# Query and key stacks of an attention layer built through DRAM, with the engines' orders relaid

**Profiler page.** One profiled execution on the slowest core, in us unless ns is written; L12 is line 12 of the kernel. 1 busy time (PEld: TensorE's weight loads), 2 busy tenths in 40 slices (PEclk: granted clock), 3 DMA queues, 4 the chain that ended last, 5 costly groups with the idle time before them and its releaser, 6 DMA issues.

```text
span 1150.3 us, 24481 instructions
## 1 busy us (share of the span) xinstructions
PE 993.6 (86%) x6556; PEld 848.0 (74%) x6556; DVE 748.2 (65%) x2331; ACT 754.5 (66%) x1795; POOL 636.2 (55%) x630
## 2 busy tenths in 40 slices
PE   4468788899898989899898999898998999889864
PEld 3358678788787878788787878787887878777752
DVE  4363648686675858586776768486866757675432
ACT  1261575868587786768586877868685878777331
POOL 2480453755655665766556656667666566654122
PEclk9995899999999999999999999999999999999986
DMA  4568354563736454554638364545647374541110
GB/s 141 120 198 242 107 133 130 145 187 115 216 96 162 148 136 137 141 165 126 203 101 217 93 169 134 139 133 137 191 120 208 101 177 133 149 152 37 54 49 9
DMA packets 162426, 159.62 MB, mean 139 GB/s; under 512 B 22284, under 2 KB 155316, under 8 KB 162388
## 3 DMA queue, kind: packets, MB, share of 16 engines
q1 hardware_dynamic: 162388, 159.17, 48.6%
HBM read 121.27 MB, written 4.24 MB: 109 GB/s over the span
## 4 chain that ended last, share of the span: by engine, by line
PE 27%; ACT 19%; issue 17%; DVE 13%; SPq 10%; POOL 6%; DMA 6%; DVEq 1%; ACTq 0%; POOLq 0%
SPq L385 10%; PE mid_ps L540 7%; PE mid_ps L677 6%; ACT probs L840 4%; ACT L813 4%; ACT L840 3%; PE pt_ps L535 3%; PE ctx_ps L624 3%; ACT hT L813 3%; DMA k_pad<-k_lo 3%; POOL bias L1232 2%; DVE xn L1092 2%; ACT z L813 2%; DMA x_in<-in_x 1%; DVE probsT L1064 1%
## 5 line engine op out<-in xcount | busy, mean ns | idle before, releaser
L1232 POOL TENSOR_TENSOR bias<-bias,mask_add 128x512 f32<-128x512 f32 x256 | 327.0, 1299 | 33.3 <-DMA bias<-in_fside 29.9
L840 ACT ACTIVATE probs<-bias,nmax 128x256 f32<-128x256 f32 x512 | 255.0, 500 | 83.5 <-DVE nmax L1052 82.2
L1052 DVE CUSTOM_DVE_ANT_0 bias<-sc_ps,bias 128x256 f32<-128x256 f32 x512 | 193.8, 418 | 89.2 <-PE sc_ps L598 83.8
L1064 DVE COPY probsT<-pt_ps 128x512 f32<-128x512 f32 x256 | 175.4, 685 | 83.6 <-PE pt_ps L535 82.7
L598 PE MATMUL sc_ps<-k_pad,q_stack 128*128 128x256 f32 x512 | 125.5, 333 | 59.9 <-DMA k_pad<-k_lo 54.4
L535 PE MATMUL pt_ps<-ident,probs 128*128 128x128 f32 x1024 | 159.0, 279 | 7.5 <-DVE probsT L1064 6.0
L535 PEld LDWEIGHTS pt_ps<-ident,probs 128*128 128x128 f32 x1024 | 124.2, 144 | 29.4 <-ACT probs L840 7.1
L540 PE MATMUL mid_ps<-x3T,wi 128*128 128x256 f32 x512 | 134.6, 410 | 2.7 <-ACT x3T L813 2.0
L598 PEld LDWEIGHTS sc_ps<-k_pad,q_stack 128*128 128x128 f32 x512 | 82.5, 197 | 66.5 <-issue 51.8
L813 ACT ACT_TABLE_LOAD x95 | 121.9, 1283 | 9.5 <-DVE u L1180 7.0
L677 PE MATMUL mid_ps<-w,hT 128*128 128x256 f32 x512 | 119.5, 382 | 3.1 <-ACT hT L813 2.2
(11 more groups left out here) (183 smaller groups left out, 2018.5 us busy)
## 6 DMA issues: line engine op xcount, KB each, us to landing
bias<-in_fside SPq DMA_DIRECT2D x128, 512.0 KB, 4.6
wi<-in_Wi SPq DMA_DIRECT2D x16, 1024.0 KB, 6.2
woe<-in_Woe SPq DMA_DIRECT2D x16, 1024.0 KB, 8.3
q_stack<-q_hi SPq DMA_DIRECT2D x64, 128.0 KB, 3.2
q_stack<-q_lo SPq DMA_DIRECT2D x64, 128.0 KB, 3.8
k_pad<-k_hi SPq DMA_DIRECT2D x128, 64.0 KB, 3.5
k_pad<-k_lo SPq DMA_DIRECT2D x128, 64.0 KB, 3.1
x_in<-in_x SPq DMA_DIRECT2D x16, 256.0 KB, 3.4
```

The costliest lines, as they stand in the source:

```text
L840: act.activation(probs[:, h % 4, t, :], bias[:, h // 2 % RING, h % 2, t, :], ACT.Exp, bias=nmax[:, h % 4, t:t + 1], scale=-1.0, accum_out= ...
L1052: dve.tensor_tensor_reduce(b, sc_ps[h % 2][:, t, :], b, -1.0, BIG, ALU.add, ALU.min, nmax[:, h % 4, t:t + 1]).then_inc(s["maxed"], 1)
L1064: dve.tensor_copy(probsT[:, slot % (2 * QUADS)], pt_ps[:]).then_inc(s["turned_sb"], 1)
L1232: pool.tensor_tensor(b, b, mask_add[:], ALU.add).then_inc(s["masked"], 1)
```

**Starting point.**

- three executions, median: 1146.54 us
- profiled execution, its time: 1151.88 us
- its span, mean granted TensorE clock: 1150.3 us, 0.956
- busy: PE, PEld, DVE, ACT, POOL: 993.6, 848.0, 748.2, 754.5, 636.2 us
- DMA: bytes, share of 16 engines' span: 159.17 MB, 48.6%

**Reference program.**

```python
x = _ln(src) * (1.0 + scale) + shift                       # per batch: 256 x 256
q = (x @ Wq + bq).reshape(B, S, 16, 16).transpose(0, 2, 1, 3)
k = (x @ Wk + bk).reshape(B, S, 16, 16).transpose(0, 2, 1, 3)
v = (x @ Wv + bv).reshape(B, S, 16, 16).transpose(0, 2, 1, 3)
scores = jnp.einsum('bhqd,bhkd->bhqk', q / math.sqrt(16), k) + attention_bias
probs = softmax(where(src_mask, -inf, scores))             # 16 heads of 256 x 256
x = x + (einsum('bhqk,bhkd->bhqd', probs, v) ... @ Wo + bo)
x = x + _gelu2((_ln(x) * g2 + beta2) @ W1 + b1) @ W2 + b2
# expert: gelu(x @ Wi[id] + bi[id]) @ Wo[id], residual, norm
# conditioned layer: two matrix norms, each with silu(scale * norm + shift) and a 256 x 256 product
# adapter: down, gelu, expert[id], up, residual, norm
```

**Modification.** Each part of q and k is now written by one DMA to a scratch in DRAM (`q_out`, `k_out`) and read back into the stacks by five DMAs for each half (`stack0`, `stack1`). The rows of the stacks are reordered, so that the source of a row is one stretch of 4 heads in DRAM, and the high and low part of q (and of k) share a tile. `stack1` moves into the iteration of its batch, and the stages of all engines are given new slots.

```diff
--- before.py
+++ after.py
@@ -45,98 +45,98 @@
 
 SCHEDULE = {
     "SP": [
-        ["l_xin", "l_wi", "l_bias"],
-        ["l_cols", "l_ep"],
-        ["l_bias"],
-        ["w_end"],
-        ["l_bias", "l_l3"],
-        ["l_mask"],
-        ["l_bias"],
-        ["w_bias", "l_bo"],
+        ["w_end", "w_bias", "l_xin", "l_rows", "l_wi", "l_cols2", "l_bias"],
+        ["l_cols"],
+        ["l_bias", "l_mask", "stack1", "w_mid"],
+        ["l_bo", "l_ep", "l_l3"],
         ["l_bias"],
         [],
-        ["l_bias", "l_cols2"],
-        ["stack0", "w_mid"],
-        ["l_bias", "l_woe", "stack1", "l_rows"],
+        ["l_bias", "q_out"],
+        ["k_out"],
+        ["l_bias"],
+        ["stack0"],
+        ["l_bias"],
         [],
         ["l_bias"],
-        ["l_out"],
+        [],
+        ["l_bias", "l_woe", "l_out"],
+        [],
     ],
     "PE": [
-        ["next", "pv2", "pv3", "rb", "turn"],
-        ["next", "h0", "turn", "wo", "h1"],
-        ["turn", "h2", "next"],
-        ["next", "h3", "tr2", "turn"],
-        ["next", "trp", "pv0", "f0", "f1", "turn"],
-        ["next", "f2", "turn", "q"],
-        ["next", "tr4", "turn", "f3"],
-        ["next", "k", "turn"],
-        ["next", "st1", "g0", "g1", "turn"],
-        ["next", "g2", "win", "g3", "turn"],
-        ["next", "st2", "pv1", "turn"],
-        ["next", "tr3", "c1", "v", "e0", "turn"],
+        ["pv2", "pv3", "turn", "next"],
+        ["next", "wo", "c1", "h0", "turn"],
+        ["next", "h1", "h2", "turn", "c2"],
+        ["next", "tr2", "h3", "turn"],
+        ["next", "trp", "f0", "f1", "turn"],
+        ["pv0", "next", "f2", "tr4", "turn"],
+        ["next", "q", "f3", "turn"],
+        ["next", "st1", "k", "turn"],
+        ["next", "g0", "g1", "g2", "turn"],
+        ["next", "b1", "win", "turn", "g3"],
+        ["next", "st2", "c3", "turn", "tr3"],
+        ["next", "pv1", "e0", "turn"],
         ["wout", "e1", "next", "turn"],
         ["next", "down", "e2", "turn"],
-        ["next", "exp", "e3", "turn"],
-        ["c2", "tr5", "up", "b1", "c3", "next", "turn"],
+        ["exp", "next", "e3", "turn"],
+        ["tr5", "up", "v", "turn", "next", "rb"],
     ],
     "ACT": [
+        ["rb", "next"],
         ["next"],
-        ["rb", "next"],
-        ["next", "tr2"],
+        ["next", "tr2", "c1"],
+        ["next", "trp"],
+        ["f1", "next"],
         ["next"],
-        ["trp", "next", "f1"],
+        ["tr4", "next"],
+        ["q", "f3", "next"],
+        ["k", "c2", "u1", "next"],
+        ["win", "next"],
+        ["next", "tr3", "u2"],
         ["next"],
-        ["next", "q", "tr4"],
-        ["f3", "next"],
+        ["next", "e1"],
+        ["down", "next"],
+        ["next", "exp", "e3"],
         ["next"],
-        ["u1", "next", "win", "k"],
-        ["next"],
-        ["tr3", "u2", "next"],
-        ["next", "e1", "down"],
-        ["next", "exp"],
-        ["next", "e3"],
-        ["c1", "next", "c2"],
     ],
     "DVE": [
-        ["c0", "vpad", "turn", "rb", "next"],
-        ["turn", "next", "wo", "h1"],
-        ["turn", "lnp", "n2", "next"],
-        ["np", "turn", "tr2", "next"],
-        ["h3", "split_qkv", "trp", "next", "turn", "ne"],
+        ["turn", "next", "c0", "vpad", "wo"],
+        ["lnp", "next", "h1", "turn"],
+        ["n2", "next", "turn"],
+        ["np", "tr2", "h3", "turn", "next"],
+        ["next", "split_qkv", "ne", "trp", "turn"],
         ["next", "turn"],
-        ["next", "turn", "s1", "q"],
-        ["next", "turn", "u1"],
-        ["g1", "next", "turn"],
-        ["next", "s2", "g3", "turn", "u2"],
-        ["turn", "k", "next"],
+        ["next", "s1", "q", "turn"],
+        ["next", "u1", "turn"],
+        ["next", "k", "g1", "turn"],
+        ["next", "turn", "s2", "split_w1", "g3"],
+        ["u2", "c3", "turn", "next"],
         ["next", "turn"],
         ["wout", "next", "turn"],
         ["next", "turn"],
-        ["next", "rinv", "turn", "split_w1", "up"],
-        ["turn", "next", "c3", "nf"],
+        ["next", "turn", "rinv"],
+        ["up", "turn", "nf", "next", "rb"],
     ],
     "POOL": [
         ["next"],
-        ["next", "resid", "wo"],
-        ["lnp", "next"],
         ["next"],
-        ["next", "h3"],
-        ["trp", "next"],
-        ["u1", "next"],
-        ["next", "q"],
+        ["wo", "lnp", "resid", "next"],
         ["next"],
         ["next"],
+        ["h3", "next", "trp"],
+        ["next"],
+        ["q", "u1", "next"],
+        ["k", "next"],
         ["next"],
         ["next"],
-        ["u2", "k", "next"],
+        ["u2", "next"],
+        ["down", "next"],
+        ["next"],
         ["g3", "next"],
-        ["down", "wout", "next"],
-        ["next", "up", "nf"],
+        ["wout", "up", "nf", "next"],
     ],
 }
 PHASE = {
-    "pre": ["lnp", "np", "trp", "q", "k", "v", "stack0", "stack1", "l_xin", "l_cols", "l_mask"],
+    "pre": ["lnp", "np", "trp", "q", "k", "v", "q_out", "k_out", "stack0", "stack1", "l_xin", "l_cols", "l_mask"],
     "att": ["vpad", "turn", "pv0", "pv1", "pv2", "rinv", "resid", "l_wi", "l_rows"],
     "mid": ["pv3", "rb", "wo", "n2", "tr2", "f0", "f1", "f2", "f3", "g0", "g1", "g2", "g3", "tr3",
             "e0", "e1", "e2", "e3", "h0", "l_woe", "l_ep", "l_bo"],
@@ -148,7 +148,11 @@
 PHASE_OF = {stage: phase for phase, stages in PHASE.items() for stage in stages}
 LAG = {"pre": -1, "att": 0, "mid": 1, "end": 2}
 ONCE = {"start": -1, "once": 0}
-LATER = {"SP": {"l_wi": 1, "l_cols2": -1, "l_rows": -1}, "PE": {"pv2": 1, "h0": 1}, "ACT": {}, "DVE": {}, "POOL": {}}
+LATER = {"SP": {"l_wi": 1, "stack1": 1},
+         "PE": {"pv2": 1, "h0": 1, "rb": -1},
+         "ACT": {},
+         "DVE": {"rb": -1},
+         "POOL": {}}
 
 TWO_PI = 2.0 * math.pi
 PI_1 = 6.28125
@@ -214,10 +218,10 @@
         x1T = sb("x1T", [P, DT, S])
         x1T_parts = [sb(f"x1T_{part}", [P, DT, S], F32R) for part in ("hi", "lo")]
         qkf = sb("qkf", [P, DT, S])
-        q_hi, q_lo, k_hi, k_lo = (sb(n, [P, DT, S], F32R) for n in ("q_hi", "q_lo", "k_hi", "k_lo"))
+        q_parts, k_parts = (sb(n, [P, DT, 2, S], F32R) for n in ("q_parts", "k_parts"))
 
         q_stack = sb("q_stack", [P, HG, S], F32R)
-        k_pad = sb("k_pad", [P, H, S], F32R)
+        k_pad = sb("k_pad", [P, DT, 2, HG // 2, S], F32R)
         vpad = sb("vpad", [P, ST, H, 2 * HD])
         bias = sb("bias", [P, RING, 2, ST, S])
         mask_in = sb("mask_in", [P, ST, S], U8)
@@ -300,7 +304,7 @@
         names = """settled w_cond w_cond2 w_vec w_qk w_v w_1 split w_rows w_mid w_end w_id consts_v consts_p
         pro_v pro_a pro_p rows_out boe_out
         x_loaded cols_loaded rows_loaded mask_loaded wi_loaded woe_loaded ep_loaded bo_loaded cols2_loaded
-        l3_loaded out_stored stack0 stack1
+        l3_loaded out_stored q_out k_out stack0 stack1
         lnp rsq_p trp_pe x1T_done x1h_done x1l_done q_pe k_pe v_pe qkf_done hi_done lo_done v_done resid_done
         scored negated masked maxed exped turned turned_sb pv_done rinv_done
         rb_pe rb_sb ctx_done wo_pe ln2 rsq_2 tr2_pe h1h_done h1l_done
@@ -316,9 +320,9 @@
                  e1_pe=4, e1_done=8, e2_pe=2, lne=9, x4T_done=2, l2=18, st_pe=2, rsq_g=2, z_done=4, y_done=2,
                  x5b_done=2, lnf=7, fin=4)
         for n in ("x_loaded cols_loaded rows_loaded mask_loaded wi_loaded woe_loaded ep_loaded bo_loaded "
-                  "cols2_loaded l3_loaded out_stored").split():
+                  "cols2_loaded l3_loaded out_stored q_out k_out").split():
             N[n] = DMA
-        N["stack0"] = N["stack1"] = 12 * DMA
+        N["stack0"] = N["stack1"] = 5 * DMA
 
         def at(eng, name, batch, k=None):
 
@@ -342,6 +346,7 @@
         woe_v = a["Woe"].rearrange("e (k p) n -> e p k n", p=P)
         rows_d = nc.dram_tensor("rows_scratch", (B, 2 * D), F32, kind="Internal").ap()
         boe_d = nc.dram_tensor("boe_scratch", (NE1, D), F32, kind="Internal").ap()
+        q_d, k_d = (nc.dram_tensor(f"{n}_scratch", (DT, 2, P, S), F32, kind="Internal").ap() for n in "qk")
 
         def k_tiles(w):
             return w.rearrange("(k p) n -> p k n", p=P)
@@ -492,17 +497,24 @@
             def stack(b, t):
                 if isinstance(b, int) and b == 0:
                     sp.wait_ge(s["consts_p"], 2)
-                at(sp, "lo_done", b)
+                at(sp, "q_out", b)
+                at(sp, "k_out", b)
                 at(sp, "scored", b - 1, HG * (t + 1))
                 pairs = HG // 2
-                for j, part in enumerate((q_hi, q_hi, q_lo, q_lo)):
-                    load(q_stack[2 * HD * j:2 * HD * (j + 1), pairs * t:pairs * (t + 1)].bitcast(F32),
-                         part[:, t, :].bitcast(F32), f"stack{t}")
-                for j, part in enumerate((k_hi, k_lo, k_hi, k_lo)):
+                load(q_stack[:, pairs * t:pairs * (t + 1)].bitcast(F32),
+                     q_d[t].rearrange("h (d g) n -> (h d) (g n)", g=pairs).unsqueeze(1)
```

(33 more changed lines are left out.)

**Predicted.** TensorE was taken as the limit, busy 185.05 of 200 us; about 3 us a batch over 15 batches, 45 us, less 5 us at the start, a few us either way: 1146.5 - 42, about 1104 us, range 1070 to 1140.

**Outcome.** Run time went down by 6.0%.

The change makes the kernel faster: 1079.53 us median (1075.61 to 1081.33) against 1146.76 us, ratio 0.9398 with a 95% interval of 0.9357 to 0.944. In the two profiled executions the span falls from 1150.3 to 1079.4 us, by 70.9 us. PE's idle time falls by 60.5 us (156.7 to 96.2 us) and its busy time by 10.4 us (993.6 to 983.2 us).

The account below looks back on a forecast made before the run.

Parts of the forecast that it names:

- The gap before the first score: On TensorE, the first score of a batch waits for the stacks, 2.7 us each; closing it gives about 45 us.
- k's low part, four slots earlier: On GpSimd, the second half of k comes late and delays the stacks; its low part is issued four slots earlier.
- the way to the other side: In-order queues of ScalarE, DVE and SyncE wait for one another, 2 us a batch beyond the gain: about 1165 us; slower 0.09.
- the halved issues: On SyncE, 12 DMAs for each half at about 0.59 us, some 14 us a batch for both; the change halves them.
- five slots hide the trip: Between store and first score, five slots of about 4 us hide the added DRAM trip of some 9 us.
- The start: In the first batch nothing hides the trip through DRAM, which costs perhaps 5 us.
- a few us either way from the new orders: Across the engines, the new slots add or take a few us in the sum.

**Why the prediction was right, and where its sum was too small.**

The main cause: in the orders of before, the stages that split q and k stood too late, so that the first score of each batch waited for its stacks, and earlier slots take this wait away. With q's low part and k moved to earlier slots in the kernel before, and nothing else but the first stack's place on SyncE, the time fell from 1144.9 to 1101.0 us (ratio 0.958 to 0.9715), 44 of the 67 us of the whole change. The other new slots give most of the rest: with all new slots and the old copies the kernel took 1082.4 us, against 1079.5 us for the full change. The DRAM scratch gives nothing that could be told from zero.

**The gap before the first score.** The prediction said that PE's idle time was mostly one gap, about 3 us a batch, and that splitting k earlier would close it. That held. In the kernel before, one batch went so: product of k done at 394.4 us, k written by ScalarE at 404.7, high part at 410.4, low part done at 412.2, SyncE's 12 issues from 413.6 to 421.3, first score at 423.2 with 2.7 us of wait. Of the 18 us from k's product to its low part, 10.3 passed before ScalarE came to it, and 4.9 more between ScalarE's end and DVE's start; both had other stages ahead of k in their orders:

```profile
404.70 0.83 ACT L813 ACTIVATE qkf<-pre_ps,vec 128x256 f32<-128x256 f32 x2
410.40 0.42 DVE L1109 CAST k_hi<-qkf 128x512 fp32r<-128x512 f32 x1
```

GpSimd's timeline of before in that batch shows what stood ahead of the low part of q, while for k GpSimd itself waited 1.87 us for DVE:

```profile
396.31 1.04 POOL L1243 TENSOR_TENSOR g_rs<-g_ve,neg_half 128x1 f32<-128x1 f32 x1 [7.75 <-DVE g_ve L1174]
397.37 2.95 POOL L1232 TENSOR_TENSOR bias<-bias,mask_add 128x512 f32<-128x512 f32 x2
400.29 1.26 POOL L1247 TENSOR_TENSOR q_lo<-qkf,q_hi 128x512 fp32r<-128x512 f32 x1
401.52 4.94 POOL L1232 TENSOR_TENSOR bias<-bias,mask_add 128x512 f32<-128x512 f32 x4
408.00 1.03 POOL L1243 TENSOR_TENSOR g_rs<-g_ve,neg_half 128x1 f32<-128x1 f32 x1 [1.54 <-DVE g_ve L1174]
410.90 1.28 POOL L1247 TENSOR_TENSOR k_lo<-qkf,k_hi 128x512 fp32r<-128x512 f32 x1 [1.87 <-DVE k_hi L1109]
```

and after the change, first ScalarE's writing of k and then GpSimd:

```profile
430.07 0.82 ACT L826 ACTIVATE qkf<-pre_ps,vec 128x256 f32<-128x256 f32 x2
```

```profile
425.50 1.29 POOL L1258 TENSOR_TENSOR q_parts<-qkf,q_parts 128x512 fp32r<-128x512 f32 x1 [3.68 <-DVE q_parts L1120]
427.52 1.04 POOL L1254 TENSOR_TENSOR g_rs<-g_ve,neg_half 128x1 f32<-128x1 f32 x1 [0.72 <-DVE g_ve L1185]
428.53 1.26 POOL L1243 TENSOR_TENSOR bias<-bias,mask_add 128x512 f32<-128x512 f32 x1
432.04 1.27 POOL L1258 TENSOR_TENSOR k_parts<-qkf,k_parts 128x512 fp32r<-128x512 f32 x1 [2.25 <-DVE k_parts L1120]
```

After, q's low part comes ahead of the inverse root, ScalarE comes to k 2.7 us behind its product (427.4 us), and k's low part is done at 433.3 us, 6 us behind the product instead of 18 us. The score comes at 451.6 us; by the latest landing of a stack copy (issued by 439.9 us, 5.8 us) some 6 us are left. GpSimd's wait of 7.75 us before, during whose last 2 us q's high part lay ready (from 394.3 us), fits what the Trainium skill says in "Perfetto Trace Analysis" (section "Tensor Engine Instruction (MATMUL, LD_WEIGHTS)"): ScalarE, DVE and GpSimd take their work strictly in order.

**The step that was incomplete.** The prediction named only k's low part, four slots earlier. That alone is not enough: with k split earlier but q's low part left in its place, the kernel took 1159.7 us, 14 us more than before. q and k pass through one tile, qkf; ScalarE then waited 3.87 us in one batch for GpSimd to read q from it before it could write k, and PE's wait for z, an input of the conditioned layer that ScalarE makes behind k, grew from 11.2 to 66.5 us. This is the way to the other side that the prediction described in general (in-order queues that wait for one another, about 1165 us), between ScalarE and GpSimd, where the prediction named ScalarE, DVE and SyncE. The full change avoids it, since it moves q too; that the forecast held without this link is luck in part.

**The fewer DMAs and the trip through DRAM.** The prediction counted the halved issues among what helps and held that five slots hide the trip. The trip is hidden. The halved issues brought no gain that the runs show: SyncE's issues for the first half did fall from 7.7 us (413.6 to 421.3) to 3.1 us (436.7 to 439.9), but the store and the later landing took it back. From k's low part to the stacks in place the SBUF copies needed 11 us in the batch above, and the DRAM way 12 us (433.3 to about 445). With the new orders and the old copies the kernel took 1082.4 us; with the old orders and the DRAM way 1143.8 us, ratio 0.9971 to 1.0013. No run halved the issues without the trip, so what they are worth by themselves stays open. The Trainium skill advises, in "DMA: Bandwidth & Descriptors" (section "Rules for kernel authors"), to issue a DMA early and to wait for it late, and to coalesce many small transfers. The first fits what gains here; the second, which came with a trip through DRAM, shows no gain here.

**The start.** The prediction took off 5 us for a trip that nothing hides there. The measurement shows no such cost: the first score came at 42.7 us after the change and at 43.0 us before. The trip does not come on top of the 12 copies but in their place: from k's low part in the first batch to the first score passed 9.7 us after the change (from 33.0 us), 10.0 us before (from 33.0 us), and 9.8 us with the DRAM way alone (31.9 to 41.7 us).

**The term that was mis-sized.** The prediction's sum was 45 us for the gap, less 5 us at the start, and "a few us either way from the new orders", added up to 42 us; without those few us the terms make 40. The gap's term held in size: 44 us with q and k alone moved, though about a third of it was busy time, as told under the clock below. The 5 us were not there. The few us were worth about 21 us: 1101.0 us with q and k alone moved, 1079.5 us with all (1082.4 us with all and the old copies). PE's waits tell where, by whole-run totals of the first two of these: for the normalised input of the first layer (xn) 16.6 to 4.9 us, for the mean of the matrix norm 17.2 to 6.5, for z 13.1 to 8.2, for the maxima of the scores 5.7 to none, and 9.1 us given back at the copies of the transposed probabilities (9.0 to 18.1). Together 23.9 us; PE's whole idle time fell by 25.4 us and its busy time rose by 5.0 us, which makes the 20.4 us between the spans. No run moved these stages one by one, so their single shares are read from the traces only.

**The clock.** The prediction counted only idle time, but PE's busy time fell too, by 10.4 us. The rows put it on the products right behind the gap: 512 products of x3T with wi, of the same shape, took 134.6 us before, 124.0 us after, and 122.5 us with q and k alone moved (before, after, and that run):

```profile
L540 PE MATMUL mid_ps<-x3T,wi 128*128 128x256 f32 x512 | 134.6, 410 | 2.7 <-ACT x3T L813 2.0
```

```profile
L553 PE MATMUL mid_ps<-x3T,wi 128*128 128x256 f32 x512 | 124.0, 385 | 1.7 <-ACT x3T L826 1.0
```

```profile
L540 PE MATMUL mid_ps<-x3T,wi 128*128 128x256 f32 x512 | 122.5, 382 | 2.7 <-ACT x3T L813 2.0
```

With q and k alone moved PE's busy time fell by 15.4 us (993.6 to 978.2), of 50.5 us between the profiled spans (1150.3 to 1099.8). In one batch before, PE stood 2.8 us for the stacks and then ran at a granted clock of 0.57 for 4 us, a mix of the half level (1.2 GHz) and the full one (2.4 GHz); in another it stood 2.7 us and the clock stayed at 1.00. Those stretches of before (us, PE, PEld, DVE, ACT and POOL busy, granted clock, DMA share, GB/s):

```profile
358.00:360.00 2.00, 0.77 (x5) 0.72 (x5) 0.00 (x0) 0.00 (x0) 0.22 (x1) 1.00 0.61 202
360.00:364.00 4.00, 4.00 (x15) 3.14 (x14) 1.56 (x6) 3.75 (x9) 0.00 (x0) 0.57 0.84 242
...
418.00:424.00 6.00, 3.25 (x18) 2.70 (x18) 1.52 (x7) 3.48 (x9) 4.25 (x4) 1.00 0.50 142
424.00:426.00 2.00, 2.00 (x12) 1.74 (x11) 1.12 (x5) 1.82 (x6) 0.00 (x0) 1.00 0.70 186
```

So a wait on the bounding engine cost more than its own length in some batches; that the wait brought the clock down is read from their order in the trace. When k alone was split earlier and PE waited 4.38 us for z, its eight products with w_in behind the wait took 3.64 us at a granted clock of 0.53, where they take 1.89 us at 1.00 in the kernel after:

```profile
397.70:401.30 3.60, 3.54 (x9) 2.89 (x10) 0.00 (x0) 2.38 (x6) 3.31 (x3) 0.53 0.19 68
```

**What to carry to other kernels.**

When the bounding engine waits for a transfer, follow the chain back from the transfer to the product that feeds it, and look for time in which a piece lies ready while an in-order engine is still at or before something else. Here 15 of the 18 us between k's product and its low part were such time, 12 us of them went with the new slots, and the copy that the profile named as releaser did not have to change. Before a stage is moved up, look at every tile that it shares with its neighbours: k could not pass q in qkf, the tile that both go through, and moving k without q made the kernel slower (1159.7 us against 1145.3). When the gap is on the engine that sets the time, count what the clock takes behind it as well.

**What was not expected of the hardware.**

A way through DRAM, with one store and five loads of up to 512 KB, took 12 us from the last part to the full stack, and 12 SBUF-to-SBUF copies took 11 us; SyncE's 12 issues of about 0.6 us, 7.7 us, are most of the latter. Between 400 and 600 us DMA's share rose from 0.51 to 0.59 and its bandwidth from 147 to 179 GB/s. With all new slots and the old copies it was 0.59 at 162 GB/s, so the rise of the share goes with the faster kernel rather than with the way through DRAM. The DRAM way alone (0.54 and 166 GB/s with the old orders) did not change the time (1143.8 us, ratio 0.9971 to 1.0013).
